# Approximate scores over four row groups, compact keys, banks from all eight, and some copies on another engine

## The diff under test

1. `approximate(n)` issues 16 bf16 matmuls of 32 partitions and 128 columns, in the order and over the row groups of `score`. The four row groups write to four banks. One semaphore `approx` stands for all.
2. `keys[n]` is 128 x 4 x 128 floats: each slot holds its own head's features, the row of ones and 15 rows of bars, prepared on the host and loaded with each batch in one transfer of 256 KB. `blank`, `barred_s` and their waits are gone; six buffers in place of five. Each spare partition now covers nine tokens (`SHARE`, `STEP`) in place of three.
3. Banks of the approximate scores (`APPROX`), the scores (`SCORES`) and the output (`OUT`) are chosen per batch from all eight.
4. Steps on another engine: `result` on DVE for 12 batches (ACT keeps 2, 4, 10, 13), in a form that needs no `shift_of` (16 of these become 4); `round_x1` on DVE for batches 6, 7, 8, 14; `copy_x1T_b` for 15, `copy_xqT` for 7 and 9 and one of two `copy_w_in` on DVE; `ternary_above` on POOL for 0, 2, 4, 6, 7.
5. All five lists are in a new order. `project(15)` stands on PE beside `weigh(5)`, before beside `weigh(8)`; `fw` and `fv` are loaded earlier, `ident`, `woT` and the first keys later. At the end `invert_sums(15)` stands on DVE ahead of `add_feed_forward(12)`; before, ahead of `add_feed_forward(13)`. The last PE steps are `transpose_xq(14)`, `transpose_xq(15)`, `feed_forward(14)`, `feed_forward(15)`; before, `feed_forward(14)` stood ahead of `transpose_xq(15)`.

```diff
-KV = 5
+KV = 6
+SHARE, STEP = 9, 13
+TOP, LEAK = 60, 3
...
-        keys, vals = ring("keys", KV, [128, HEADS, TOK]), ring("vals", KV, [128, HEADS, SLOT])
+        keys, vals = ring("keys", KV, [128, GROUPS, TOK]), ring("vals", KV, [128, HEADS, SLOT])
...
             def load_keys(n):
-                for s in range(GH):
-                    sp.dma_start(keys[n % KV][SLOT * s:SLOT * s + HD, s::GH, :], ctxK[n, s]).then_inc(keys_in[n % KV], 16)
+                sp.dma_start(keys[n % KV][:], ctxK[n]).then_inc(keys_in[n % KV], 16)
...
-            def approximate(n, c):
+            def approximate(n):
-                high = keys[n % KV][:, GH * c:GH * (c + 1), :].rearrange("p h k -> p (h k)").bitcast(bf16)
-                nc.tensor.matmul(p[ROWS + c][:], x1T_b[n % 2][:, c, :], high[:, 1::2],
-                                 start=True, stop=True).then_inc(approx[c], 1)
+                high = keys[n % KV][:].rearrange("p g k -> p (g k)").bitcast(bf16)[:, 1::2]
+                for g in range(GROUPS):
+                    for s in range(GH):
+                        slot = slice(SLOT * s, SLOT * (s + 1))
+                        last = nc.tensor.matmul(p[APPROX[n][s]][:, g * TOK:(g + 1) * TOK], x1T_b[n % 2][slot, g, :],
+                                                high[slot, g * TOK:(g + 1) * TOK], start=True, stop=True)
+                last.then_inc(approx, 1)
...
+            def ternary_above(n):
+                nc.gpsimd.tensor_scalar(above[n % 2][:], x2[n % 2][:], TH_X, None, ALU.is_gt).then_inc(above_done_pool, 1)
...
+            def round_x1(n):
+                nc.vector.tensor_copy(x1_b[n % 2][:, :, 0:HD], x1[n % X1R][:, :, 0:HD]).then_inc(x1_b_done_dve, 1)
+            def copy_x1T_b(n):
+                nc.vector.tensor_copy(x1T_b[n % 2][:], tile16(X1BT[n], GROUPS, TOK)).then_inc(x1T_b_copied_dve, 1)
+            def copy_xqT(n):
+                nc.vector.tensor_copy(xqT_s[n % 2][:], tile16(XQT[n], 2, TOK)).then_inc(xqT_copied_dve, 1)
+            def result(n):
+                nc.vector.tensor_scalar(res[n % 2][:], r3[n % 2][:], neg[2][n % 2][:],
+                                        rstd[2][n % 2][:], ALU.add, ALU.mult).then_inc(out_ready_dve, 1)
...
             def row_max(n, c):
-                nc.vector.tensor_reduce(x1[n % X1R][:, GH * c:GH * (c + 1), HD],
-                                        p[ROWS + c][:].rearrange("p (h k) -> p h k", h=GH), AX.X, ALU.max,
+                nc.vector.tensor_reduce(x1[n % X1R][:, c::GH, HD],
+                                        p[APPROX[n][c]][:].rearrange("p (h k) -> p h k", h=GH), AX.X, ALU.max,
                                         negate=True).then_inc(maxed[c], 1)
```

More of the change, by code:

```diff
@@ new lines, in _ @@
+            score(14)
+            pe.wait_ge(maxed[3], 16)
+            feed_forward(8)
+            pe.wait_ge(outT_copied, 13)
+            transpose_out(12)
+            pe.wait_ge(maxed[2], 16)
+            transpose_x1(15)
+            pe.wait_ge(added[2], 9)
+            pe.wait_ge(masked[0], 14)
+            pe.wait_ge(vals_in[1], 48)
+            weigh(13, 0)
+            pe.wait_ge(exps[2], 15)
+            pe.wait_ge(masked[0], 15)
+            pe.wait_ge(vals_in[2], 48)
+            weigh(14, 0)
@@ new lines, in _ @@
+            exponentials(7, 0)
+            round_x1(10)
+            exponentials(7, 3)
+            exponentials(7, 2)
+            exponentials(7, 1)
+            act.wait_ge(x1T_b_done, 10)
+            copy_x1T_b(9)
+            act.wait_ge(x1_done, 12)
+            round_x1(11)
+            act.wait_ge(yT, 14)
+            copy_yT(13)
+            act.wait_ge(x1T_b_done, 11)
+            copy_x1T_b(10)
+            act.wait_ge(xqT, 5)
+            copy_xqT(4)
+            deviations(3, 2)
@@ new lines, in _ @@
+            exponentials(12, 2)
+            exponentials(12, 1)
+            act.wait_ge(x1T_b_done, 15)
+            copy_x1T_b(14)
+            exponentials(12, 3)
+            act.wait_ge(x1_done, 16)
+            round_x1(15)
+            exponentials(12, 0)
+            act.wait_ge(x1T_done, 14)
+            copy_x1T(13)
+            act.wait_ge(xqT, 9)
+            copy_xqT(8)
+            deviations(9, 1)
+            deviations(6, 2)
+            act.wait_ge(pv_done[2], 12)
+            copy_outT(11)
@@ new lines, in _ @@
+            straight_products(12)
+            dve.wait_ge(above_done_pool, 2)
+            ternary(2)
+            invert_sums(4)
+            result(0)
+            dve.wait_ge(rden_done, 5)
+            divide(4)
+            negative_mean(1, 2)
+            dve.wait_ge(att_done, 5)
+            add_cross_attention(4)
+            dve.wait_ge(rstd_done[0], 10)
+            normalise_x1(9)
+            dve.wait_ge(added[1], 5)
+            negative_mean(4, 1)
+            dve.wait_ge(rstd_done[1], 4)
@@ new lines, in _ @@
+            dve.wait_ge(squared, 15)
+            sum_squares(14)
+            dve.wait_ge(above_done, 2)
+            ternary(3)
+            row_max(7, 0)
+            dve.wait_ge(ffn, 3)
+            add_feed_forward(2)
+            dve.wait_ge(rsA_squared, 14)
+            half_step(13)
+            dve.wait_ge(added[2], 3)
+            negative_mean(2, 2)
+            dve.wait_ge(half_done, 14)
+            refine_norms(13)
+            dve.wait_ge(rstd_done[2], 2)
+            result(1)
+            row_max(7, 3)
@@ new lines, in _ @@
+            row_max(12, 2)
+            row_max(12, 1)
+            dve.wait_ge(attended, 16)
+            dve.wait_ge(x1_done, 14)
+            dve.wait_ge(x_in[3], 48)
+            add_attention(15)
+            row_max(12, 0)
+            dve.wait_ge(ffn, 6)
+            add_feed_forward(5)
+            row_max(12, 3)
+            dve.wait_ge(rstd_done[1], 8)
+            dve.wait_ge(added[2], 6)
+            normalise_x2(7)
+            negative_mean(5, 2)
+            dve.wait_ge(approx, 14)
@@ new lines, in _ @@
+            row_max(13, 3)
+            row_max(13, 2)
+            dve.wait_ge(out_done, 10)
+            invert_sums(9)
+            negative_mean(15, 0)
+            dve.wait_ge(ffn, 7)
+            add_feed_forward(6)
+            dve.wait_ge(above_done_pool, 5)
+            ternary(7)
+            row_max(13, 0)
+            dve.wait_ge(rstd_done[0], 15)
+            normalise_x1(14)
+            dve.wait_ge(rstd_done[1], 9)
+            dve.wait_ge(added[2], 7)
+            normalise_x2(8)
@@ L2658, in _ @@
+            ternary(8)
+            dve.wait_ge(rstd_done[2], 6)
+            dve.wait_ge(stored[1], 32)
+            result(5)
+            dve.wait_ge(approx, 15)
+            row_max(14, 0)
+            row_max(14, 2)
+            row_max(14, 1)
+            add_cross_attention(10)
+            dve.wait_ge(x1T_b_done, 16)
+            copy_x1T_b(15)
+            row_max(14, 3)
             dve.wait_ge(ffn, 8)
             add_feed_forward(7)
-            dve.wait_ge(added[2], 8)
+            dve.wait_ge(out_done, 12)
@@ L2674, in _ @@
[L2674 to L2687 removed]
+            dve.wait_ge(rstd_done[2], 7)
@@ L2716, in _ @@
+            result(7)
+            add_cross_attention(12)
+            dve.wait_ge(xqT, 10)
+            copy_xqT(9)
+            dve.wait_ge(rstd_done[2], 9)
+            dve.wait_ge(stored[0], 64)
+            result(8)
+            dve.wait_ge(above_done, 6)
+            ternary(10)
+            dve.wait_ge(added[1], 13)
+            negative_mean(12, 1)
             dve.wait_ge(ffn, 10)
             add_feed_forward(9)
-            dve.wait_ge(rstd_done[2], 9)
-            shift_of(8, 2)
+            dve.wait_ge(out_done, 14)
@@ L2757, in _ @@
             normalise_x2(12)
-            shift_of(9, 2)
+            dve.wait_ge(out_done, 15)
+            invert_sums(14)
             dve.wait_ge(x2_done, 13)
             ternary_above(12)
+            dve.wait_ge(rden_done, 15)
+            divide(14)
+            dve.wait_ge(att_done, 15)
+            add_cross_attention(14)
+            ternary(12)
+            dve.wait_ge(rstd_done[2], 10)
+            dve.wait_ge(stored[1], 64)
+            result(9)
+            dve.wait_ge(added[1], 15)
@@ L2761, in _ @@
+            negative_mean(14, 1)
+            dve.wait_ge(out_ready_dve, 8)
+            dve.wait_ge(ffn, 12)
+            add_feed_forward(11)
+            dve.wait_ge(out_done, 16)
+            invert_sums(15)
+            dve.wait_ge(added[2], 12)
+            dve.wait_ge(rstd_done[1], 14)
+            normalise_x2(13)
+            negative_mean(11, 2)
+            dve.wait_ge(x2_done, 14)
+            ternary_above(13)
+            divide(15)
             dve.wait_ge(rstd_done[2], 11)
             shift_of(10, 2)
-            dve.wait_ge(out_done, 15)
```

3129 lines of the change are left out of this document (1443 added, 1686 removed).

## What the kernel has to compute

```python
q, kv = x @ W_q.T, x @ W_kv.T                      # per head: fft over its 16 features,
qf, kvf = unit(fft(q)), unit(fft(kv))              # each head's spectrum made a unit vector
x = LN(x + ifft(qf * cumsum(kvf, tokens)).real @ W_o.T)
s = (x_h @ ctx_h.T) / sqrt(16)                     # 16 heads, causal; keys and values are ctx
x = LN(x + softmax(s) @ ctx_h)
x_q = 0.5 * sign(x) where |x| > 0.33 else 0
x = LN(x + x_q @ (ternary(weight) + variation).T)
```

## Baseline

| | |
|---|---|
| time, median of 3 (range) | 166.7 us (166.58 to 167.3) |
| profiled execution: its own time | 166.76 us |
| profiled execution: span of the trace | 165.0 us |
| busy: PE, DVE, ACT, POOL | 89%, 85%, 78%, 58% of the span |
| mean granted TensorE clock | 0.97 |
| DMA | 14.56 MB in all |

### One profiled run, no edit

How to read it: one execution, slowest core, us unless ns; L and a number is a source line. 1 busy time by engine, 2 the same in 40 slices (tenths; PEclk the granted TensorE clock), 3 DMA queues, 4 the chain that set the end, 5 groups by cost and what they waited for, 6 DMA issues and landing times.

```text
span 165.0 us, 4546 instructions
## 1 busy us (share of the span) xinstructions
PE 146.9 (89%) x1612; PEld 98.6 (60%) x1629; DVE 140.1 (85%) x428; ACT 128.2 (78%) x342; POOL 95.1 (58%) x205
## 2 busy tenths in 40 slices
PE   7999999998999998999999999999899979897460
PEld 2746656567657556676776767765667647564230
DVE  0289899999999899989898989999899998868830
ACT  3466488888695986778989788878989979798642
POOL 4031550482690786156769834888477786778511
PEclk9999999999999999999999999999999999999855
DMA  3986566212033722122101554130312210101101
GB/s 107 288 270 177 175 161 216 79 52 68 0 116 106 204 63 60 35 57 76 36 0 38 162 156 99 56 105 2 90 41 43 96 28 2 36 32 36 64 34 64
DMA packets 16583, 14.56 MB, mean 88 GB/s; under 512 B 2352, under 2 KB 14512, under 8 KB 16560
## 3 DMA queue, kind: packets, MB, share of 16 engines
q1 hardware_dynamic: 16560, 14.26, 29.5%
HBM read 12.16 MB, written 2.10 MB: 86 GB/s over the span
## 4 chain that ended last, share of the span: by engine, by line
PE 47%; DVE 28%; ACT 15%; issue 4%; POOL 4%; POOLq 0%; ACTq 0%
PE p L727 8%; PE p L778 6%; PE p L747 6%; DVE x L2121 5%; ACT dev L1474 5%; PE p L762 5%; PE p L805 4%; PE p L768 3%; PE p L792 3%; ACT probs L1456 3%; PE p L785 3%; DVE ssq L2038 3%; PE p L733 2%; DVE unit L2054 2%; DVE r L2082 2%
## 5 line engine op out<-in xcount | busy, mean ns | idle before, releaser
L349 POOL TENSOR_SCALAR_AFFINE_SELECT probs<-probs 128x512 f32<-128x512 f32 x64 | 41.5, 664 | 10.1 <-ACT probs L1456 9.5
L2121 DVE TENSOR_REDUCE x<-p 128x4 f32<-128x512 f32 x64 | 41.7, 683 | 1.7 <-PE p L762 1.0
L1456 ACT ACTIVATE probs<-p 128x512 f32<-128x512 f32 x64 | 34.7, 595 | 4.7 <-PE p L778 4.5
L727 PE MATMUL p<-w_in,xT_s 128*128 128x512 f32 x64 | 30.3, 603 | 0.7 <-ACT w_in L1416 0.4
L343 POOL TENSOR_TENSOR rstd<-ve,power 128x1 f32<-128x1 f32 x48 | 26.9, 563 | 2.4
L338 POOL TENSOR_SCALAR ve<-spread 128x1 f32<-128x1 f32 x48 | 10.5, 218 | 29.6 <-ACT dev L1474 27.8
L1474 ACT ACTIVATE dev<-r,neg 128x256 f32<-128x256 f32 x48 | 24.2, 505 | 4.3 <-DVE neg L2094 4.2
L778 PE MATMUL p<-x1T,keys 32*128 32x128 f32 x512 | 18.8, 283 | 1.2 <-ACT x1T L1452 0.8
L778 PEld LDWEIGHTS p<-x1T,keys 32*128 32x128 f32 x512 | 15.8, 186 | 5.7 <-DVE x L2121 3.8
L785 PE MATMUL p<-probs,vals 128*32 128x128 f32 x512 | 18.1, 276 | 0.9 <-DVE att L2131 0.5
L762 PE MATMUL p<-keys,x1T_b 128*128 128x512 bf16 x47 | 16.4, 391 | 1.7 <-ACT probs L1456 1.1
(11 more groups left out here) (71 smaller groups left out, 282.8 us busy)
## 6 DMA issues: line engine op xcount, KB each, us to landing
vals<-ctxV SPq DMA_DIRECT2D x16, 256.0 KB, 2.9
x_s<-x SPq DMA_DIRECT2D x16, 128.0 KB, 2.7
xT_s<-xT SPq DMA_DIRECT2D x16, 128.0 KB, 2.6
keys<-ctxK SPq DMA_DIRECT2D x64, 32.0 KB, 2.2
out<-res SPq DMA_DIRECT2D x16, 128.0 KB, 1.7
wq_s<-w_q SPq DMA_DIRECT2D x1, 256.0 KB, 2.7
wkv_s<-w_kv SPq DMA_DIRECT2D x1, 256.0 KB, 3.7
woT_s<-w_oT SPq DMA_DIRECT2D x1, 256.0 KB, 3.9
```

The costliest lines, as they stand in the source:

```text
L349: nc.gpsimd.affine_select(out=part, in_=part, compare_op=ALU.is_ge, fill=0.0, base=0, pattern=[[0, GH], [1, TOK]], channel_multiplier=-1). ...
L727: last = nc.tensor.matmul(p[PROJ[n]][:], xT_s[n % XR][:, g, :], w_in[:, g, :], start=(g == 0), stop=(g == 1))
L1456: nc.scalar.activation(probs[n % 2][:, c, :, :].rearrange("p g q -> p (g q)"), p[ROWS + c][:], ACT.Exp, scale=HD ** -0.5).then_inc(exps[c], 1)
L2121: nc.vector.tensor_reduce(x1[n % X1R][:, GH * c:GH * (c + 1), HD], p[ROWS + c][:].rearrange("p (h k) -> p h k", h=GH), AX.X, ALU.max, nega ...
```

## A guess before measuring

PE and DVE, nearly equally full, were taken to bound the kernel. Start 10.1 + DVE body work 130.7 + DVE idle 6.6 + tail 13.5 = 160.9 us span, giving 162.6 us; range 157.5 to 168.

## Timing with the edit

The edit saved 3.7% of the run time.

The kernel after takes 160.72 us, the median of four runs (160.63 to 160.78), against 166.69 for the kernel before: a ratio of 0.9634 with a 95% interval of 0.961 to 0.9658. Forecast were 162.6 us and a range of 157.5 to 168. The profiled execution took 160.63 us, with a span of 158.9; outside it lie 1.73 us, about as much as before. A few executions (one of e3, the others of the kernel before) took 234 to 245 us at a granted clock of about 0.56, and stand in no time or ratio here.

The account below looks back on a forecast made before the run.

Parts of the forecast that it names:

- likeliest case: Whole kernel: the forecast's own case, 162.6 us within 159 to 165.5, chance 0.58.
- DVE's work in the body: Between the first 10.1 us and invert_sums(15): DVE's work goes from 132.4 to 130.7 us.
- Idle in the body: DVE's idle between start and tail: falls from 10.1 to 6.6 us, bounds 3 and 10.1; least certain term.
- The two bank waits: PE waiting for shared banks, behind exponentials and once behind row_max: 2.2 us, counted toward less DVE idle.
- The tail: From invert_sums(15) to the end: 13.5 us after 12.4, two feed_forward back to back at 1.2 GHz; bounds 12.2 and 15.
- The price of a row-group record: Approximate scores on PE: 0.029 us per matmul, as in score, 0.46 for sixteen; floor 0.23.
- The border: PE, switching between whole-array and row-group work: about 0.1 us each, 35 more, 3.5 us in all.
- PE's body: PE's work between start and tail: from 134.1 to 129.5 us, with a net -3.7 from approximate scores and borders.
- That one engine alone would buy little: Whole kernel: PE 89% and DVE 85% busy, nearly equally full, so speeding up one alone buys little.
- Row groups in series: Approximate scores on PE: bf16 row groups don't overlap, 0.060 us a record, time 171.3 us; chance 0.09.
- Shared bound: DVE in the body: stays the bound, idle stays 10.1 us, time 166.2 us, no change; chance 0.13.
- Queues on DVE: DVE's list: 15 waits for stores and POOL's comparisons cost 0.5 us each, time 170 us; chance 0.08.

Follow-up runs that it names:

- e3: Kernel after with each group of sixteen bf16 approximate-score matmuls issued twice; 162.77 us, ratio 0.9762.
- e1: Kernel after with approximate scores made by four whole-array bf16 matmuls of 512 columns again, single semaphore kept; 165.17 us, ratio 0.9898.
- e6: Kernel before with row_max over 64 of the 128 keys of each head; 164.75 us, ratio 0.9861.
- e8: Kernel before with only one of the three bf16 parts of the feed-forward weights; 164.49 us, ratio 0.9855.
- e2: Kernel after with all 16 results on ACT and shift_of back on DVE; 162.56 us, ratio 0.9725.
- e4: Kernel after with blank's work put back as five copies into unread tiles, three on DVE, two on ACT; 164.68 us, ratio 0.9844.
- e7: Kernel after with only one of the three bf16 parts of the feed-forward weights; 160.34 us, ratio 0.9604.
- e10: Kernel after with whole-array approximate scores for batches 8 to 15 alone; 162.58 us, ratio 0.9724.
- e5: Kernel after with row_max over 64 of the 128 keys of each head; 157.70 us, ratio 0.9445.
- e9: Kernel after with whole-array approximate scores for batches 0 to 7 alone; 162.76 us, ratio 0.9766.
- e11: Kernel after with all sixteen ternary_above on DVE, five of them moved from POOL; 161.69 us, ratio 0.9677.

## Review

### Why the prediction was right, and where its sizes were off

The kernel was forecast faster by the likeliest case, and 162.6 us stands 1.9 us above the 160.7 measured. Its four terms, 10.1 + 130.7 + 6.6 + 13.5, came out as 10.1 + 130.7 + 5.7 + 12.4.

- *DVE's work in the body*: forecast 130.7, measured 130.73. In the whole kernel 141.5 was forecast and 140.4 came. Single prices were off both ways: `result` 0.504 for 0.439, `round_x1` 0.390 for 0.37, `copy_xqT` 0.286 for 0.35, `copy_x1T_b` 0.414 for 0.6. That the sum of the body fits so closely owes something to luck.
- *Idle in the body*: 6.6 forecast, 5.7 measured, the term called least certain. Its reason, shared banks and ACT's queue, was not tested by itself: no run has the new order with the old banks. The two bank waits of the earlier trace rows, 2.2 us, are down to 0.2 us behind exponentials in PE's waits after, but `score` now waits 1.7 us for `row_max`. What the runs show is that the row groups, for which the prediction had put nothing into this term, carry over half of it: with whole-array matmuls in the new banks DVE's idle is 139.67 - 131.58 = 8.1 us again (e1), which gives back 2.4 of the 4.4 us by which it had fallen. So that 6.6 came so near 5.7 is in part luck.
- *The tail*: 13.5 forecast, 12.4 measured. The cause is the clock: the last two `feed_forward` were priced at 1.2 GHz, and in the execution profiled the granted clock was 0.87 from 152 to 154 us, so most of their matmuls still had 2.4. Its DVE work was 7.6 us, forecast 8.7, but that made no difference: e1 has the same 7.6.

```profile
152.36 1.69 PE L829 MATMUL p<-w_ffn,xqT_s 128*128 128x256 bf16 x12
```

In e1, where the granted clock had already fallen (0.50 from 156 to 158 us), the same twelve take 2.74 us, and its tail is 13.5 us, as forecast.

- *The price of a row-group record* was the step that was mis-sized: the prediction took 0.029 us from `score`, which is float32, and the bf16 ones took 0.013. Sixteen cost 0.23 us, the floor it had named, and one `approximate` shows as 0.41 us where it expected 0.6 to 0.7. The Trainium skill's limit of some 25 ns between starts ("TensorE: Matmul & The Clock Gate", the section on 56 ns) doesn't hold here between matmuls on different row groups, where the median is 4 ns. The border was mis-sized the other way: e1 has 24 borders fewer (75 against 99) and 10.9 us more streaming, but from the first `sum_squares` on PE is busy only 6.6 us more, which puts a border near 0.2 us rather than 0.1. This is an estimate, since the ends of matmuls are modelled. The two errors nearly cancel. A third is hidden in the start of the sum, 134.1 for PE's body before, which was nearer 135.6 (e6): that PE's body was forecast at 129.5 and came out at 129.8 is luck. The drain at a change of tiling mode that the Trainium skill states ("TensorEngine Tiling (Array Packing)", Key Properties) agrees in kind with these 0.2 us.
- *That one engine alone would buy little* holds. Before, 15 us less of DVE gives 2.3 (e6) and 5 us less of PE (forecast as 6.9) 2.4, mostly tail (e8). After, they give 3.2 and 0.5.
- *Rivals.* Row groups in series: excluded by e3 and by the 0.41 us of one `approximate`. Shared bound: the idle did not stay. Queues on DVE: the kernel after has no DVE wait for a store or a comparison in its list of waits. That DVE is "the bound" after the change is only half of it: e2 frees DVE and loses, and e1 and e3 load PE and lose. DVE's list, PE's floor 4 us below it, and the chains between them set it together.

What made the 6.1 us: the row groups, with the one semaphore kept, 4.4 (e1), if they alone are taken out; order, banks, blanks and moves together 1.7 without them. The single parts undone one by one add up to more, 4.4 + 3.5 + 1.5 + 0.7 = 10.1, as each was taken from an order made for all of them, e4 puts back more than there had been, and the clock of the tail is in some of them. By the bodies they are 4.3 + 2.6 + 1.4 + 0.7 = 9.0, of a body that is 6.8 shorter. The share of the bank tables alone stays open: taking them back in the new order would need other waits all through, and it wasn't tried.

### What to carry to other kernels

Where two engines are both near 90%, read a change by what it does to the floor of each: relief for one is worth little more than the distance to the other, here 2 to 4 us for 15. Matmuls of 32 partitions on four row groups and four banks reached the full factor of four here in bf16 at 128 columns (0.23 us for sixteen more, against 0.91); count the borders to whole-array work against them, about 0.2 us each here by estimate. A step that costs more on the busier engine can still pay there, if it removes a hop between engines near the end, as `result` did (e2).

### What was not expected of the hardware

The same first matmuls take a different time in each execution. PE's timeline of the first fold in the kernel after and in e1, whose lists are the same up to there:

```profile
4.20 1.92 PE L723 MATMUL p<-dft_s,wq_s 128*128 128x128 f32 x8
```

```profile
4.17 1.05 PE L723 MATMUL p<-dft_s,wq_s 128*128 128x128 f32 x8
```

A matmul is 0.42 us long in the first and 0.275 in the second; in e7 it is 0.417, as in the first. The first projection then starts at 8.18, 7.13 and 8.39 us, though the granted clock is given as 1.00 for the stretch in all three. That the clock is the cause is a guess, which this row doesn't support.

At the other end the last twelve feed-forward matmuls take 1.69 to 1.78 us (after, e10) or 2.74 to 2.77 (e1 to e5, e9, e11), with a granted clock of 0.50 while they run in e1: 1.1 us of tail. Both together are wider than several of the differences above, so bodies were compared from the first `sum_squares` on. The two ends don't go together: among the profiled executions there are late starts with a fast tail (after) and with a slow one (e4, e9), and early starts with a slow tail (e1, e3, e5, e11) and with a fast one (e10). The tail of e7 is short, 12.3 us, because it has fewer matmuls; they ran at a granted clock of 0.50.
